# A selective-scan layer on 8 cores: taps of the first convolutions, C rows and the last chunk's output are placed anew

### Which function is being tuned?

```python
def layer(x):                                  # (8, 2048, 1024)
    x = x + layernorm(mamba(layernorm(x)))
    return x + layernorm(layernorm(x) @ W[idx] + b[idx])   # idx: argmax of logits + gumbel(u)

def mamba(h):
    x, z = split(h @ W_in)                     # 2 x 2048 channels
    x = silu(causal_conv4(x) + conv_b)         # four taps per channel
    dt_in, B, C = split(x @ W_x)               # 1024, 16, 16
    dt = softplus(dt_in @ W_dt + b_dt)
    # for each of 16 states: h_t = exp(dt*A) * h_(t-1) + dt*B*x;  y = sum_s h*C + x
    return (selective_scan(x, dt, -exp(A_log), B, C) * silu(z)) @ W_out
```

### Which lines change?

Chunk 0's convolutions all run on VectorE in three fused steps; the fourth tap is a pass of ScalarE from PSUM, which writes the accumulator. GpSimd has no part in them. Rows 8 to 11 of C for chunk 0 are made ahead of the first scan, rows 12 to 15 under scans 4, 5, 8 and 10. The third statistics of a tail block move from step 5 to 7, with what follows them (rstd 6 to 8, norm and sum 8 to 10, store 13 to 15). In the last chunk the gate writes into `ub` in place of the tile of u, and the output projection reads it there, with no way through DRAM: 14 of the 16 products of three of its eight PSUM groups are issued under the last 21 scans before the end. The last chunk's rows of x are loaded from tile 14 on, each into a place of its own.

```diff
+        wxf = [wxr[:, i * 2048:(i + 1) * 2048].bitcast(F32) for i in range(2)]
@@ tail_set
+            xrx = xr if c < LASTC or lt == 0 else (cacc if lt == 1 else wxf[lt - 2])
@@
-        crep_time = {s: 8 + i for i, s in enumerate((4, 5, 8, 10, 12, 13, 14, 15))}
+        crep_time = {s: 12 + i for i, s in enumerate((4, 5, 8, 10))}
@@ on_pool
-            return c > 0 or j % 4 == 1
+            return c > 0
@@ sync_xr, c == LASTC
                 if lt >= 2:
-                    e.wait_ge(po_tail.sem, po_tail.of("out", c, lt - 2))
+                    e.wait_ge(pe_g.sem, pe_g.of("xp", LASTC, 4 + lt))
@@ sync_between
+            if c == LASTC and it == 14 and s >= 12:
+                sync_xr(e, LASTC, s - 12)
-                if it in (3, 6, 9, 12) and s == 13:
+                if it in (3, 6, 9, 12) and s == 15:
@@ sync_program, after the loop
-            sync_yg(e, NC * NT - 1)
-            sync_ygl(e, LASTC, 0)
...
             for lt in range(4):
                 sync_out(e, LASTC, lt)
-                if lt + 2 < 4:
-                    sync_xr(e, LASTC, lt + 2)
@@ pool_program
-            for j in range(1, 16, 4):
-                pool_conv(e, 0, j)
@@ new
+        def pe_out_last(e, lt, n2, k0, k1):
+            if k0 == 0:
+                pe_open(e, "out", LASTC, lt, n2)
+            ps = bank_of[("out", LASTC, lt, n2)]
+            e.wait_ge(v_ss.sem, v_ss.of("gate", LASTC * NT + k1 - 1))
+            for k in range(k0, k1):
+                mm = e.matmul(ps[:, 0:CH], uslot(LASTC, k)[:, lt * 128:(lt + 1) * 128],
+                              wr[:, k * 1024 + n2 * 512:k * 1024 + n2 * 512 + 512], start=(k == 0), stop=(k == 15))
...
@@ pe_between
+            o = g - G(LASTC, 14, 10)
+            if 0 <= o < 21:
+                lt, n2 = ((0, 0), (0, 1), (1, 0))[o // 7]
+                pe_out_last(e, lt, n2, o % 7 * 2, o % 7 * 2 + 2)
@@ tensor_program, before pe_wt(e, 0); scalar_program has ac_crep in the same place
+            for s in range(8, 12):
+                pe_crep(e, 0, s)
@@ tensor_program, after the loop
-                        pe_out(e, LASTC, lt, n2, 0)
-                        pe_out(e, LASTC, lt, n2, 1)
+                        pe_out_last(e, lt, n2, 14 if 2 * lt + n2 < 3 else 0, 16)
@@ ac_raw
+            if c == 0:
+                e.activation(conv_slots(c, j)[1], ps[:, 0:CH], AF.Identity, scale=wcol[:, j * 4 + 3:j * 4 + 4])
@@ v_conv
-            e.tensor_scalar(a, raw[:, 0:CH], wcol[:, j * 4:j * 4 + 1], None, ALU.mult).then_inc(
-                v_cv.sem, v_cv.up("tap", c, j, 0))
-            for k in range(1, 4):
+            for k in range(3):
...
@@ v_gate
+            if n >= LASTC * NT:
+                dst = uslot(LASTC, n - LASTC * NT)
@@ v_between (scalar_program's rstd 6 to 8, pool_norm3 and pool_sum 8 to 10)
-            if c > 0 and it in (3, 6, 9, 12) and s == 5:
+            if c > 0 and it in (3, 6, 9, 12) and s == 7:
```

More of the change, by code:

```diff
@@ L156, in build_nc @@
         ld_sz = [sig(f"ld_sz{i}", 16) for i in range(2)]
-        ld_ygl = [sig(f"ld_ygl{i}", 16) for i in range(2)]
-        ld_xr = [sig(f"ld_xr{i}", 16) for i in range(2)]
+        ld_ygl = sig("ld_ygl", 16)
+        ld_xr = [sig(f"ld_xr{i}", 16) for i in range(4)]
         st_z = [sig(f"st_z{i}", 16) for i in range(2)]
@@ L215, in tail_set, with xr_sem @@
         def tail_set(c, lt):
+            xrx = xr if c < LASTC or lt == 0 else (cacc if lt == 1 else wxf[lt - 2])
             if c == LASTC and lt % 2 == 1:
-                return da[:, 0:D], cacc[:, 0:D], dtt[:, 0:D], lnb, hl[:, 0:D], 1
-            return mb, xr, fb, l2, l2T[:, 0:D], 0
+                return da[:, 0:D], xrx, dtt[:, 0:D], lnb, hl[:, 0:D], 1
+            return mb, xrx, fb, l2, l2T[:, 0:D], 0
+        def xr_sem(c, lt):
+            return ld_xr[lt if c == LASTC else 0]
         def ln_src(c, r):
@@ L258, in wx_before @@
             return (c, d - NWX) if d >= NWX else (c - 1, 8 - NWX + d)
[L260 to L264, removed]
         def xz(k):
@@ L307, in sync_ygl @@
         def sync_ygl(e, c, lt):
[L308 to L313, removed]
+            if lt >= 1:
                 e.wait_ge(pe_g.sem, pe_g.of("out", c, lt - 1, 1))
@@ L320, in sync_ygl @@
             t0 = c * CH + lt * 128
-            e.dma_start(out=dst.rearrange("p (n t) -> p n t", n=16),
+            e.dma_start(out=ygl[:, 0:2048].rearrange("p (n t) -> p n t", n=16),
                         in_=d_yg[:, :, t0:t0 + 128].rearrange("n p t -> p n t")).then_inc(
-                            ld_ygl[p].sem, ld_ygl[p].up(c, lt))
+                            ld_ygl.sem, ld_ygl.up(c, lt))
         def sync_xr(e, c, lt):
-            _, xrx, _, _, _, p = tail_set(c, lt)
+            xrx = tail_set(c, lt)[1]
             if c == LASTC:
                 if lt >= 2:
-                    e.wait_ge(po_tail.sem, po_tail.of("out", c, lt - 2))
+                    e.wait_ge(pe_g.sem, pe_g.of("xp", LASTC, 4 + lt))
                 elif lt == 1:
@@ L341, in sync_xr @@
             t0 = c * CH + lt * 128
-            e.dma_start(out=xrx[:, 0:D], in_=dx[t0:t0 + 128, :]).then_inc(ld_xr[p].sem, ld_xr[p].up(c, lt))
+            e.dma_start(out=xrx[:, 0:D], in_=dx[t0:t0 + 128, :]).then_inc(
+                xr_sem(c, lt).sem, xr_sem(c, lt).up(c, lt))
         def sync_out(e, c, lt):
@@ L352, in sync_between @@
             g = G(c, it, s)
-            if s == LAG + 3 and n > 0:
+            if s == LAG + 3 and 0 < n <= LASTC * NT:
                 sync_yg(e, n - 1)
+            if c == LASTC and it == 14 and s >= 12:
+                sync_xr(e, LASTC, s - 12)
             if s == LAG + 5:
@@ L469, in pool_conv @@
                 e.wait_ge(ac_silu.sem, ac_silu.of(*divmod(n - 2, NT)))
-            elif j == 1:
-                e.wait_ge(ld_cw.sem, ld_cw.of("all"))
-                e.wait_ge(pe_g.sem, pe_g.of("ht", 0, 2, 1))
             e.tensor_scalar(a, raw[:, 0:CH], wcol[:, j * 4:j * 4 + 1], 1.0, ALU.mult, ALU.mult).then_inc(
@@ L504, in pool_x2 @@
         def pool_x2(e, c, lt):
-            mx, xrx, _, _, _, p = tail_set(c, lt)
-            e.wait_ge(ld_xr[p].sem, ld_xr[p].of(c, lt))
+            mx, xrx = tail_set(c, lt)[0:2]
+            e.wait_ge(xr_sem(c, lt).sem, xr_sem(c, lt).of(c, lt))
             e.wait_ge(tail_norm(c).sem, tail_norm(c).of("norm1", c, lt))
@@ L598, in pool_between @@
             if c > 0:
-                if it in (3, 6, 9, 12) and s == 8:
+                if it in (3, 6, 9, 12) and s == 10:
                     pool_norm3(e, c - 1, (it - 3) // 3)
@@ L705, in pe_out @@
         def pe_out(e, c, lt, n2, half):
-            yt, yp = ygl_of(c, lt)
             if half == 0:
                 if n2 == 0:
-                    e.wait_ge(ld_ygl[yp].sem, ld_ygl[yp].of(c, lt))
+                    e.wait_ge(ld_ygl.sem, ld_ygl.of(c, lt))
                     e.wait_ge(ld_wo.sem, ld_wo.of("all"))
@@ L713, in pe_out @@
             for k in range(half * 8, half * 8 + 8):
-                mm = e.matmul(ps[:, 0:CH], yt[:, k * 128:(k + 1) * 128],
+                mm = e.matmul(ps[:, 0:CH], ygl[:, k * 128:(k + 1) * 128],
                               wr[:, k * 1024 + n2 * 512:k * 1024 + n2 * 512 + 512], start=(k == 0), stop=(k == 15))
@@ L717, in pe_out @@
                 mm.then_inc(pe_g.sem, pe_g.up("out", c, lt, n2))
+        def pe_out_last(e, lt, n2, k0, k1):
[6 more added lines that the diff above has]
+                              wr[:, k * 1024 + n2 * 512:k * 1024 + n2 * 512 + 512], start=(k == 0), stop=(k == 15))
+            if k1 == 16:
+                mm.then_inc(pe_g.sem, pe_g.up("out", LASTC, lt, n2))
         def pe_ffn(e, c, lt, n2):
@@ L917, in ac_raw @@
                 conv_done(e, 0, j - 4)
+                e.wait_ge(ac_silu.sem, ac_silu.of(0, j - 4))
             e.copy(raw[:, 0:3], tails[:, j * 3:j * 3 + 3]).then_inc(ac_silu.sem, ac_silu.up("halo", c, j))
             e.copy(raw[:, 3:3 + CH], ps[:, 0:CH])
+            if c == 0:
+                e.activation(conv_slots(c, j)[1], ps[:, 0:CH], AF.Identity, scale=wcol[:, j * 4 + 3:j * 4 + 4])
             e.wait_ge(ac_silu.sem, ac_silu.of("halo", c, j))
@@ L1121, in ac_between @@
                 ac_rstd(e, v_tail, (c - 1, (it - 2) // 3, 2), 32)
-            if c > 0 and it in (3, 6, 9, 12) and s == 6:
+            if c > 0 and it in (3, 6, 9, 12) and s == 8:
                 ac_rstd(e, v_tail, (c - 1, (it - 3) // 3, 3), 48)
@@ L1153, in scalar_program @@
             ac_softplus(e, 0)
+            for s in range(8, 12):
+                ac_crep(e, 0, s)
             ac_wt(e, 0)
@@ L1208, in v_conv @@
             e.wait_ge(ac_g.sem, ac_g.of("xz", c, "x", j))
-            e.tensor_scalar(a, raw[:, 0:CH], wcol[:, j * 4:j * 4 + 1], None, ALU.mult).then_inc(
-                v_cv.sem, v_cv.up("tap", c, j, 0))
-            for k in range(1, 4):
-                e.wait_ge(v_cv.sem, v_cv.n)
+            for k in range(3):
+                if k > 0:
+                    e.wait_ge(v_cv.sem, v_cv.n)
```

(15 more changed lines are left out.)

### What does the profiler show before the change?

One profiled execution on the slowest core, in us unless ns is written; L12 is line 12 of the kernel. 1 busy time (PEld: TensorE's weight loads), 2 busy tenths in 40 slices (PEclk: granted clock), 3 DMA queues, 4 the chain that ended last, 5 costly groups with the idle time before them and its releaser, 6 DMA issues.

```text
span 1936.0 us, 34292 instructions; the slowest of 8 cores (1921.6 to 1936.0 us)
## 1 busy us (share of the span) xinstructions
PE 1380.9 (71%) x8883; PEld 728.4 (38%) x9057; DVE 1732.9 (90%) x1615; ACT 1316.3 (68%) x2337; POOL 1044.9 (54%) x883
## 2 busy tenths in 40 slices
PE   6577677777867777687867767777866676667675
PEld 2244343333443334344444334333443333333322
DVE  6637999989999999999999999999999999999933
ACT  4367788887677777777667777777676665666512
POOL 6612478885566786776456776767252223332012
PEclk9788798988979898988978898988987777786678
DMA  9425445664533333433423343351511211211021
GB/s 164 83 48 106 94 71 95 103 108 93 99 54 59 80 63 79 73 77 74 102 34 66 61 90 67 67 101 34 99 23 40 55 34 39 60 23 28 12 68 66
DMA packets 103628, 134.96 MB, mean 70 GB/s; under 512 B 41620, under 2 KB 66452, under 8 KB 103444
## 3 DMA queue, kind: packets, MB, share of 16 engines
q0 software_dynamic: 34992, 73.84, 25.5%
q1 hardware_dynamic: 68452, 58.93, 10.3%
HBM read 181.40 MB, written 25.17 MB: 107 GB/s over the span
## 4 chain that ended last, share of the span: by engine, by line
DVE 30%; PE 25%; issue 18%; ACT 13%; POOL 10%; DMA 3%; DVEq 1%; ACTq 0%; POOLq 0%; SPq 0%
DVE hl L1231 19%; PE psX L745 6%; PE psG L674 5%; PE psG L661 4%; DVE hm L1243 4%; ACT da L1014 4%; PE psY L761 3%; DVE st L1180 3%; POOL cacc L480 2%; POOL lnb L477 2%; DMA win<-w_in 2%; PE psG L701 1%; ACT L1014 1%; PE psG L728 1%; DVE ygs L1252 1%
## 5 line engine op out<-in xcount | busy, mean ns | idle before, releaser
L1014 ACT ACTIVATE da<-dtt,pa 128x512 f32<-128x512 f32 x1024 | 721.8, 720 | 410.4 <-DVE hl L1231 408.8
L1231 DVE TENSOR_TENSOR_SCAN hl<-da,hcol,psX 128x512 bf16<-128x512 f32 x768 | 923.2, 1259 | 15.0 <-PE psX L745 11.6
L745 PE MATMUL psX<-diagB,wT 128*128 128x128 bf16 x4096 | 445.6, 239 | 412.7 <-DVE hl L1231 393.1
L745 PEld LDWEIGHTS psX<-diagB,wT 128*128 128x128 bf16 x4096 | 306.9, 105 | 680.0 <-issue 602.8
L761 PE MATMUL psY<-hm,ident_sb 128*128 128x512 bf16 x915 | 403.8, 442 | 2.4 <-DVE hl L1231 2.4
L1243 DVE TENSOR_TENSOR hm<-hl,crep 128x2048 bf16<-128x2048 bf16 x256 | 359.5, 1404 | 10.7 <-ACT crep L983 10.5
L1231 DVE TENSOR_TENSOR_SCAN hl<-da,psX 128x512 bf16<-128x512 f32 x256 | 294.2, 1201 | 57.0 <-PE psX L745 47.3
L454 POOL TENSOR_TENSOR dtt<-dtt,sp 128x512 f32<-128x512 f32 x64 | 82.7, 1293 | 318.3 <-ACT sp L1003 317.9
L661 PE MATMUL psG<-hT,win 128*128 128x512 bf16 x876 | 236.3, 415 | 16.2 <-DMA win<-w_in 10.3
L480 POOL TENSOR_TENSOR cacc<-cacc,lnb 128x512 f32<-128x512 f32 x156 | 216.6, 1388 | 23.7 <-POOL lnb L477 0.9
L477 POOL TENSOR_SCALAR lnb<-craw,wcol 128x512 f32<-128x512 f32 x144 | 139.9, 971 | 25.0 <-POOL cacc L480 17.0
(11 more groups left out here) (133 smaller groups left out, 1687.8 us busy)
## 6 DMA issues: line engine op xcount, KB each, us to landing
win<-w_in POOLq DMA_DIRECT2D x112, 256.0 KB, 5.7
wdt<-w_dt POOLq DMA_DIRECT2D x64, 256.0 KB, 5.2
wxr<-w_x POOLq DMA_DIRECT2D x28, 512.0 KB, 6.0
xr<-x SPq DMA_DIRECT2D x21, 512.0 KB, 6.1
d_sz<-zst SPq DMA_DIRECT2D x64, 128.0 KB, 2.7
szl<-d_sz SPq DMA_DIRECT2D x64, 128.0 KB, 2.8
d_yg<-ygs SPq DMA_DIRECT2D x64, 128.0 KB, 1.8
ygl<-d_yg SPq DMA_DIRECT2D x14, 512.0 KB, 5.0
```

Of the source, the lines that this page charges most:

```text
L745: mm = e.matmul(psX[g % NX][:, q * 128:(q + 1) * 128], wT[:, p * CH + q * 128:p * CH + (q + 1) * 128], diagB[:, s * CH + q * 128:s * CH + ...
L1014: e.activation(da[:, b:b + CH], dtt[:, p * CH:(p + 1) * CH], AF.Exp, scale=pa[:, it * 16 + s:it * 16 + s + 1]).then_inc(ac_da.sem, ac_da.u ...
L1231: e.tensor_tensor_scan(hl[:, q * CH:(q + 1) * CH], da[:, b:b + CH], psX[g % NX][:, 0:CH], init, ALU.mult, ALU.add).then_inc(v_ss.sem, v_ss ...
```

### What were the times without the change?

| what | value |
|---|---|
| time, median of 3 (lowest, highest) | 1940.88 us (1935.49, 1953.77) |
| profiled execution: its time; its span, slowest core | 1937.56 us; 1936.0 us |
| busy: PE, DVE, ACT, POOL | 71%, 90%, 68%, 54% |
| first scan starts; last scan ends | 120.3 us; 1842.4 us |
| VectorE busy, 200 to 1820 us | 1560.7 of 1620.0 us |
| TensorE clock granted, 200 to 1820 us; 1820 to 1850 us | 0.87; 0.61 |
| the DMA engines' busy share, 30 to 60 us; 200 to 1820 us | about 1.0; 0.35 |

### Did it help?

The kernel now needs 2.8% less time.

The changed kernel takes 1887.71 us (median of 4 runs, 1886.32 to 1889.63) against 1938.22 us for the kernel before, measured beside it; the ratio is 0.9724, 95% interval 0.967 to 0.9778. The profiled execution took 1888.1 us, its slowest core 1886.6 us. In some executions the cores of a die ran at a lower granted clock and took longer; their times are left out of all that follows, which leaves three of four for two experiments and two of four for a third.

The account below looks back on a forecast made before the run. VectorE, 90% busy, was taken to set the pace, so time is won only where it waits or around the scans: 8 + 5 + 13 + 17 = 43 us less, 1898 us, 8 in 10 between 1884 and 1920.

Parts of the forecast that it names:

- First convolutions: 8 us forecast: Chunk 0's convolutions: 48 fused steps with GpSimd quiet take 41 us, against 48 us before; counted as 8 us gained.
- 48 us now between 27 and 75 us: Convolutions before the change: VectorE's stage was taken to run from 27 to 75 us, 48 us, against 41 us after.
- ScalarE's extra pass, feared as the pace: Convolutions: one more pass of about 0.6 us a tile keeps ScalarE just below VectorE's pace, at some 2.3 us a tile.
- C rows: 5 us forecast: First tile: VectorE waits 10.5 us for crep; four rows made ahead of the scans hide behind softplus; 5 us gained.
- part comes back as waits for TensorE: First tile: part of the 10.5 us of crep waits returns as waits for TensorE, leaving 5 us.
- Loop: 13 us forecast: Steady loop: third statistics wait eleven times for ScalarE's copy, at most 2.1 us each; two scans later it is done: 13 us.
- End: 13 + 7 - 3 = 17 us forecast: After the last gate: 13 us from store, load and first matmuls, 7 us from x loads, 3 us lost under the scans.
- The 3 us were to be lost by 42 products: Last 21 scans: 42 matmuls of 0.43 us, with some 0.4 us of TensorE free per scan, lose 3 us.
- is likely to be granted 2.4 GHz once it is busier: Last 21 scans: TensorE, at 1.2 GHz there, likely gets 2.4 GHz with the added matmuls, so only 3 us are lost.
- The way to no gain that I named: TensorE's slow clock delays last scans 10 us, ScalarE paces convolutions, weight waits return: 1927 us; chance of within 1%: 0.10.

### Why was the prediction nearly right in the sum, and off in the size of each term?

The kernel went from 1938.22 to 1887.71 us because VectorE, whose chain of work sets the time, gets through four places sooner. In the first convolutions its work is shorter (46.1 us busy before, 34.7 after), in the other three it waits less. The places are worth: the end 20 to 21 us, the first convolutions 13.3 us, the C rows 8.4 us, the later third statistics 7.5 us. The last three were each undone alone and came back; of the end, only the early products were, which are worth 7.3 us of it. The forecast was 1898 us, from 8 + 5 + 13 + 17 = 43 us less. The places and their causes were right, the sizes were not: three terms were too small and one too large, and that the one took back nearly half of what the three lacked is luck. The forecast also started from 1940.88 us, 2.7 us above the median of all four times of the kernel before.

**First convolutions: 8 us forecast, 13.3 us measured (12.4 us in the stage, 0.9 us behind it).** The step that failed is the "48 us now between 27 and 75 us": the first fused step does not begin at 27 us but at 23.7, and the stage takes 50.9 us. After the change it takes 38.5 us, not 41, since only two of a tile's three steps have the full gap between them: a tile takes 2.4 us. And 48 less 41 is 7, where 8 was counted. The reasons given hold: VectorE's fused steps take 0.75 us with GpSimd quiet where they took 1.01 us in the mean, and each tile has one step less on VectorE. Together they are worth more than one by one. With all tiles on VectorE in four steps and GpSimd idle the stage took 47.4 us; with GpSimd's four tiles kept and the fourth tap on ScalarE, 44.8 us; with both as before, 51.0 us. One alone gives 3.6 or 6.2 us, both 12.5 us. ScalarE's extra pass, feared as the pace, is none: behind its first step VectorE waits 0.5 us in the stage.

**C rows: 5 us forecast, 8.4 us measured.** The step "part comes back as waits for TensorE" was sized at half, by guess. In the first tile VectorE's waits for crep went from 10.5 us to nothing, while all its other waits grew from 4.6 to 6.2 us. With the rows made as before, the tile took 50.2 us instead of 42.0 and the kernel 1895.28 us. Ahead of the first scan the four rows cost nothing: 44.5 us with them and 44.8 without from the last convolution step to the first scan.

**Loop: 13 us forecast, 7.5 us measured.** That the third statistics, moved two scans later, find ScalarE's copy done is right: VectorE's waits for the expert output fell from 17.4 us to 0.5. What failed is the step from a wait removed to time gained, which took GpSimd for free. The move also puts GpSimd's sum on VectorE's product of four states in the last chunk, which then takes 2.49 to 2.77 us instead of 1.20. Over the three later chunks VectorE's slowed products cost 8.0 us more than with the statistics at their old step, 4.1 us of it by that sum in the last chunk; for the 3.9 us in the other two the cause is not shown. In the last chunk, where hardly any wait was left to remove (1.4 us from 1450 us on), the move loses: 385.0 us with it, 383.5 us without. With it undone in all chunks the traces have 7.5 us more in the loop, and the three times are 5 to 12 us above the changed kernel's.

**End: 13 + 7 - 3 = 17 us forecast, 20.1 us measured core by core (21.4 us between the medians).** All three numbers were off. For the store, the load and the first 32 products behind the last gate 13 us were forecast: up to the first statistics 16.6 us are gained, 15.2 behind the gate's start and 1.5 ahead of it, as TensorE, at its faster clock, is done sooner with its products ahead of the gate. For the two loads of x 7 us were forecast: from the first statistics on 3.4 us are gained, as TensorE's products now stand where the loads stood. The 3 us were to be lost by 42 products under the last scans, and none was: the last chunk takes 385.0 us with them and 385.1 us without. The forecast that TensorE "is likely to be granted 2.4 GHz once it is busier" came true: the granted clock of the last 18 us of scans is 1.00, against 0.59 in the kernel before and 0.62 with the same products held back. Held back, they cost 7.3 us in the end's trace and 4.8 us in the time. The Trainium skill, "TensorE: Matmul & The Clock Gate", section "What's actually happening", says that the throttled state is the default and activity releases it; the trace agrees. The way to no gain that I named (TensorE at 1.2 GHz to the end, ScalarE as the pace of the convolutions, waits returning for weights) therefore did not open.

### What carries over to other kernels?

Where one engine is over 90% busy, look for the places in which it waits at the edges and between, move the producer or the consumer by a step or two, and then read the duration of its instructions again, not only its waits: a wait removed can come back inside them. An unchanged busy total can hide work that got shorter in one place and longer in another. Work given to GpSimd is not free for VectorE; here VectorE did 16 tiles alone faster than 12 beside GpSimd. Spare TensorE time under a stage that lets its clock fall can be cheaper than it looks: here the added work raised the clock that it was paid in.

### What did the runs show of the hardware that was not expected?

GpSimd slows VectorE's instructions, and by how much depends on what GpSimd runs and on which of the two began first. The fused step of 128x512 f32, which reads two tensors from SBUF, took 0.75 us with GpSimd idle; beside GpSimd's convolutions it took 0.86 to 1.30 us in the mean per tile group, and up to 1.78 us. The multiply of one 128x512 f32 tensor took 0.48 us with GpSimd idle and 0.70 to 1.04 us in the mean per tile group beside it, in the kernel before.

The bf16 product of 128x2048 took 1.20 us alone. GpSimd's sum of two f32 tensors of 128x1024 takes 2.35 us. In the eight profiles, all cores, 368 products began 0.06 to 2.26 us into such a sum, and each ended 1.08 to 1.12 us behind the sum's end, however long that made it (1.20 to 3.38 us): it waited for the sum's end rather than shared with it. Where the two began within 0.05 us of each other (32 times), the product took 1.20 us and the sum over 3.4. The Trainium skill, "SBUF — State Buffer", section "SBUF: two separate sides", describes an exclusive lock on a port pair that VectorE and GpSimd share, held for the whole instruction by whichever starts first. These numbers fit that.

GpSimd's tensor_scalar of 3.8 us on one 128x1024 f32 tensor does not fit a lock for the whole of that instruction. The 240 products that began 0.3 to 1.0 us into it took 1.31 to 1.95 us and ended 2.25 to 2.33 us after its start, and the 1860 that began 1.1 us or more into it took 1.20 us, as if alone. So in these traces it held the product up only in its first 1.2 us; why is not shown.
